# A graph network on one core: a ring of sixteen gathered rows with later freeing, table building moved between engines and stages

**Profiler page.** One profiled execution on the slowest core, in us unless ns is written; L12 is line 12 of the kernel. 1 busy time (PEld: TensorE's weight loads), 2 busy tenths in 40 slices (PEclk: granted clock), 3 DMA queues, 4 the chain that ended last, 5 costly groups with the idle time before them and its releaser, 6 DMA issues. The chain is left out here.

```text
span 4135.2 us, 68983 instructions
## 1 busy us (share of the span) xinstructions
PE 2920.0 (71%) x12429; PEld 1620.3 (39%) x12430; DVE 2572.0 (62%) x4950; ACT 1769.8 (43%) x3868; POOL 2876.1 (70%) x2928
## 2 busy tenths in 40 slices
PE   7688801588888666766557776866778891888878
PEld 6455500356666243444334443432222340222224
DVE  9799905667777674444544445756667761666665
ACT  1122200466666563444334444324555550555554
POOL 7777777477666467777777777676777765777760
PEclk9899955799999885667766677888999995999999
DMA  3222101566555153333343333325766711676763
GB/s 112 85 91 94 56 9 33 174 177 176 173 171 172 37 151 100 104 104 103 102 135 103 102 104 103 77 55 170 205 204 203 205 61 50 192 205 203 206 181 115
DMA packets 211010, 527.37 MB, mean 128 GB/s; under 512 B 63734, under 2 KB 71038, under 8 KB 210492
## 3 DMA queue, kind: packets, MB, share of 16 engines
q0 software_dynamic: 157600, 413.73, 34.7%
q1 hardware_dynamic: 53314, 112.45, 8.4%
HBM read 482.49 MB, written 43.49 MB: 127 GB/s over the span
## 5 line engine op out<-in xcount | busy, mean ns | idle before, releaser
L1545 PE MATMUL g_part<-g_rows,g_hot 128*128 x3328 | 1512.1, 593 | 612.7 <-SPq L1459 519.7
L1527 DVE TENSOR_TENSOR k_acc<-k_acc,g_part 128x256 f32 (+1 forms) x1664 | 920.3, 553 | 731.9 <-PE g_part L1545 597.6
L1545 PEld LDWEIGHTS g_part<-g_rows,g_hot 128*128 128x128 f32 x3328 | 709.1, 234 | 1415.2 <-issue 1351.6
L1480 ACT ACTIVATE g_rows<-g_rows,k_rec 128x256 f32<-128x256 f32 (+1 forms) x1176 | 680.7, 579 | 829.7 <-DMA g_rows<-hidden_scaled,g_index 279.7
L1496 POOL DMA_INDIRECT g_rows<-x,g_index x784 | 763.5, 974 | 276.8 <-issue 186.2
L1159 POOL DMA_INDIRECT at_rows<-h_table,at_index x392 | 412.5, 1052 | 215.2 <-issue 112.1
L1184 ACT ACTIVATE at_rows<-at_rows,gat_att 128x128 f32<-128x128 f32 x1176 | 386.4, 391 | 213.4 <-PE at_part L1214 174.8
L1496 POOL DMA_INDIRECT g_rows<-x_scaled_w,g_index x392 | 379.3, 968 | 130.7 <-issue 94.8
L1496 POOL DMA_INDIRECT g_rows<-hidden_scaled,g_index x392 | 380.1, 970 | 125.1 <-issue 88.6
L631 POOL DMA_INDIRECT edges_by_dst<-fr_records,f_dst_slots x392 | 377.1, 962 | 119.5 <-issue 117.7
L1210 PE MATMUL at_part<-at_rows,at_hot 128*128 x832 | 355.9, 509 | 108.0 <-SPq L1148 86.3
(11 more groups left out here) (400 smaller groups left out, 3536.5 us busy)
## 6 DMA issues: line engine op xcount, KB each, us to landing
f_rows<-low_rows SPq DMA_DIRECT2D x28, 896.0 KB
x<-n_out SPq DMA_DIRECT2D x75, 256.0 KB, 3.6
n_x<-x SPq DMA_DIRECT2D x50, 256.0 KB, 3.3
g_rows<-x,g_index POOLq DMA_INDIRECT x784
f_x_in<-in_x SPq DMA_DIRECT2D x25, 256.0 KB, 2.7
h_table<-f_h SPq DMA_DIRECT2D x25, 256.0 KB
gat_h_all<-h_table SPq DMA_DIRECT2D x5, 1280.0 KB, 18.3
n_x<-in_x SPq DMA_DIRECT2D x25, 256.0 KB
```

Of the source, the lines that this page charges most:

```text
L1480: act.activation(rows[:, n, :], rows[:, n, :], ACT.Copy, scale=col(rec[:, :, R_W], g * BT + (h * BT + n))).then_inc(weighed, 1)
L1527: dve.tensor_tensor(here, here, part[u % RING][:, 0:width].unsqueeze(1), ALU.add).then_inc(added, 1)
L1545: pe.matmul(part[u % RING][:, 0:width], hot[:, u % (2 * HOTS), :], rows[:, bass.ds(place[n], 1), :].rearrange("p o f -> p (o f)"), start=T ...
```

**Old kernel.**

| what | value |
| --- | --- |
| time, median of 3 runs | 4145.84 us (4133.84 to 4146.42) |
| the profiled execution, its own time / span | 4136.99 us / 4135.2 us |
| PE, DVE, ACT, POOL busy | 2920.0, 2572.0, 1769.8, 2876.1 us |
| stage mx | 662.3 to about 753 us |
| `attention_sums`, first to last gather issued | 755.1 to 1350.8 us |
| g1, g2: first to last gather issued | 1552.2 to 2049.8 us, 2083.9 to 2583.2 us |
| g3, g4: first gather issued, last of g4 | 2799.7 us, 3503.8 us, 4011.4 us |
| n1: stage's first transfer, first VectorE instruction | 1437.4 us, 1444.2 us |
| ScalarE, one weighing of 128x512 f32 | mean 722 ns |
| granted TensorE clock, in g1, in `attention_sums` | 0.67, 0.99 |

**Reference program.**

```python
# layer 0: attention over the edges, 4 heads of 128
h = (x @ W).reshape(n, 4, 128)
alpha = leaky_relu(a_src[src] + a_dst[dst] + a_edge)
att = softmax_over_edges_of_each_dst(alpha)
out = segment_sum(h[src] * att[:, :, None], dst)        # then batch norm
# layer 1: two convolutions of width 256 and 512 (summed at width 256)
out = segment_sum(h[src] * norm[:, None], dst)
# layer 2: sum of x[src] * edge_weight by dst, width 512
# layer 3: support[dst] * edge_weight summed by src, width 512
```

**Change tried.** The ring of rows in `attention_sums` and `aggregate` has sixteen places in place of eight, with one semaphore for each, and `LAG` is 8 in place of 3: ScalarE may come to tile j when the pairs of tile j - 8 are summed, and the gather of tile j + 8 is freed then. The building of a pair table moves into a class, `PairTable`. Of its rows three are now written by ScalarE, and an addition that VectorE did is done by a small matmul. The table by source is built at the start of `gat_output`, not in `attention_weights`. In `attention_weights` the selection for the destination table comes after the `same` and `top` steps; GpSimd's clearing of `acc` is gone and ScalarE does it with one activation, between its copy of `R_LOCAL` and its wait for `ends_turned`.

```diff
-LAG = 3
+LAG = BT
+class PairTable:
+    def mark(self, dve):
+        at, pair = self.k.columns[0:NT, :], self.w.pair
+        upto, some, less, late = (pair[:, i, self.here] for i in range(4))
+        dve.tensor_scalar(self.marks[0][:, 0:TILES], at[:, 0:TILES], upto, None, ALU.is_ge)
+        dve.tensor_scalar(self.marks[1][:, 0:TILES], at[:, 0:TILES], upto, less, ALU.is_ge, ALU.mult)
+        dve.tensor_scalar(self.marks[2][:, 0:EC], at[:, 0:EC], late, some, ALU.is_ge, ALU.mult).then_inc(self.marked, 1)
+    def sums(self, pe):
+        pe.wait_ge(self.marked, 1)
+        for i, width, first in ((1, TILES, 1), (0, TILES, None), (2, EC, 2 * BT + 1 - LAG)):
+            last = pe.matmul(self.banks[i][:, 0:width], self.k.ones[0:NT, :], self.marks[i][:, 0:width],
+                             start=True, stop=first is None)
+            if first is not None:
+                last = pe.matmul(self.banks[i][:, 0:width], self.k.ones[0:1, :], self.k.columns[0:1, first:first + width],
+                                 start=False, stop=True)
+            last.then_inc(self.summed, 1)
+    def needs(self, dve):
+        dve.wait_ge(self.summed, 1)
+        dve.tensor_scalar(self.need, self.banks[1][0:ROWS_T, 0:TILES], float(EC), None, ALU.min).then_inc(self.needed, 1)
+    def rows(self, act):
+        act.wait_ge(self.needed, 1)
+        act.copy(self.table[T_NEED:T_NEED + 1, 0:TILES], self.need[T_NEED:T_NEED + 1, :])
+        act.wait_ge(self.summed, 3)
+        act.copy(self.table[T_NODES:T_NODES + 1, 0:TILES], self.banks[0][T_NODES:T_NODES + 1, 0:TILES])
+        act.copy(self.table[T_DONE:T_DONE + 1, 0:EC], self.banks[2][T_DONE:T_DONE + 1, 0:EC]).then_inc(self.told, 1)
...
# attention_weights
-                pool.memset(acc[:, :, :], 0.0).then_inc(filled, 1)
-                pe.wait_ge(marked, 1)
-                for key, banks in enumerate(((p_tab, p_ends, p_carry), p_t)):
-                    for i in range(3):
-                        last = pe.matmul(banks[i][:, 0:TILES_PAD], k.ones[0:NT, :], marks(i, key), start=True, stop=True)
-                    last.then_inc(summed, 1)
+                pairs.sums(pe)
-                pe.wait_ge(tabled, 2)
+                pairs.rows(act)
                 evict(0, rec[:, 0:EC, :].bitcast(I32), R_ROW).then_inc(evicted_act, 1)
...
                 act.copy(rec[:, 0:TILES, R_LOCAL], p_t[2][:, 0:TILES]).then_inc(evicted_act, 1)
+                act.activation(acc[:, :, :], k.ones[:, 0:1].unsqueeze(2).broadcast_to([P, NT + 1, ACCW]), ACT.Copy,
+                               scale=0.0).then_inc(filled, 1)
                 act.wait_ge(ends_turned, 1)
...
-                for key, (table, banks) in enumerate(((dst_table, (p_tab, p_ends, p_carry)), (src_table, p_t))):
-                    dve.wait_ge(summed, key + 1)
-                    ...
-                selection(dve, k, sel, base, most[:, 0, 0:TILES], R).then_inc(chosen, 1)
+                pairs.mark(dve)
...
                 c.run(dve.tensor_tensor(top[:, :, :], edge_z, own_z, ALU.max))
+                pairs.needs(dve)
+                dve.wait_ge(pairs.needed, 1)
+                selection(dve, k, sel, base, pairs.need, R).then_inc(chosen, 1)
...
                 last.then_inc(scanned, 1)
+                pairs.places(dve)
# attention_sums; aggregate alike, with its own width and table
-        rows = s.sb("rows", [P, BT, F])
+        rows = s.sb("rows", [P, 2 * BT, F])
-        gathered = [s.sem(f"gathered{n}") for n in range(BT)]
+        gathered = [s.sem(f"gathered{n}") for n in range(2 * BT)]
-                            rows[:, n, :], None, h_table,
-                            bass.IndirectOffsetOnAxis(index[:, h, n:n + 1], 0)).then_inc(gathered[n], 16)
+                            rows[:, h * BT + n, :], None, h_table,
+                            bass.IndirectOffsetOnAxis(index[:, h, n:n + 1], 0)).then_inc(gathered[h * BT + n], 16)
-                        act.wait_ge(gathered[n], g * 16 + (h + 1) * 16)
+                        act.wait_ge(gathered[h * BT + n], g * 8 + 16)
-                act.sem_inc(freed, BT - LAG)
+                act.sem_inc(freed, 2 * BT - LAG)
# gat_output
                 product.begin(pe)
+                pairs.sums(pe)
...
+                pairs.mark(dve)
+                pairs.needs(dve)
+                pairs.places(dve)
                 dve.wait_ge(constant, 32)
...
+                pairs.rows(act)
```

More of the change, by code:

```diff
@@ L835, in selection, with __init__, places @@
     return last
-def attention_weights(nc, k, w, by_dst, node_rows, rec, att, acc, dst_table, src_table, background):
+class PairTable:
+    def __init__(self, k, s, w, key, table, banks, marks, need, place):
+        self.k, self.w, self.here, self.table = k, w, slice(key, key + 1), table
+        self.banks, self.marks, self.need, self.place = banks, marks, need, place
+        self.marked, self.summed, self.needed, self.told, self.placing = (
+            s.sem("pt_" + n) for n in ("marked", "summed", "needed", "told", "placing"))
+    def mark(self, dve):
[22 more added lines that the diff above has]
+        act.copy(self.table[T_DONE:T_DONE + 1, 0:EC], self.banks[2][T_DONE:T_DONE + 1, 0:EC]).then_inc(self.told, 1)
+    def places(self, dve):
+        dve.wait_ge(self.needed, 1)
+        dve.tensor_scalar(self.place, self.need[T_PLACE:T_PLACE + 1, :], float(2 * BT - 1), None, ALU.add).then_inc(self.placing, 1)
+        dve.wait_ge(self.placing, 1)
+        return dve.tensor_scalar(self.table[T_PLACE:T_PLACE + 1, 0:TILES], self.place, 2 * BT - 1, None, ALU.bitwise_and)
@@ L845, in attention_weights @@
+def attention_weights(nc, k, w, by_dst, node_rows, rec, att, acc, dst_table, background):
     R, LAST = ROWS_T, SPAN - 1
@@ L853, in attention_weights @@
         whole_f, frac_f, some = s.sb("whole_f", [NT, 3, 2]), s.sb("frac_f", [NT, 2]), s.sb("some", [NT, 2])
-        late = s.sb("late", [NT, 2])
-        number, upto = s.sb("number", [NT, 2]), s.sb("upto", [NT, 2])
-        passed, minus = s.sb("passed", [NT, 2, TILES_PAD]), s.sb("minus", [NT, P])
+        number = s.sb("number", [NT, 2])
+        passed, minus = s.sb("passed", [NT, TILES]), s.sb("minus", [NT, P])
         base, sel = s.sb("base", [P, SPAN // P]), s.sb("sel", [R, SPAN // P, TILES])
@@ L865, in attention_weights @@
         low, high = top, s.sb("high", [R, HEADS, SPAN])
[L868 to L875, removed]
         p_edge = s.ps("p_edge", [P, F])
@@ L888, in attention_weights @@
         constant = s.sem("constant")
-        numbered, ranked, marked, summed, tabled, chosen = (s.sem(n) for n in (
-            "numbered", "ranked", "marked", "summed", "tabled", "chosen"))
+        numbered, ranked, chosen = (s.sem(n) for n in ("numbered", "ranked", "chosen"))
+        pairs = PairTable(k, s, w, 0, dst_table, (p_tab, p_ends, p_carry), (passed, high[0:NT, 0, :], high[0:NT, 1, :]),
+                          most[:, 0, 0:TILES], most[T_PLACE:T_PLACE + 1, 1, 0:TILES].bitcast(I32))
         SEEN = 3
@@ L940, in spread @@
                     if counts:
-                        last = pe.matmul(p_t[c % 4][:, 0:TILES], minus[:, :], passed[:, 0, 0:TILES], start=False, stop=True)
+                        last = pe.matmul(p_t[c % 4][:, 0:TILES], minus[:, :], passed[:, :], start=False, stop=True)
                     last.then_inc(turned, 1)
@@ L1031, in _ @@
                 dve.tensor_tensor(number[:, :], number[:, :], some[:, :], ALU.mult).then_inc(numbered, 1)
-                dve.tensor_scalar(late[:, :], whole_f[:, 0, :], float(LAG), None, ALU.add)
-                c.run(dve.scalar_tensor_tensor(some[:, :], frac_f[:, :], 0.0, some[:, :], ALU.is_gt, ALU.mult))
+                dve.tensor_scalar(w.pair[:, 3, :], whole_f[:, 0, :], float(LAG), None, ALU.add)
+                dve.scalar_tensor_tensor(w.pair[:, 2, :], frac_f[:, :], 0.0, some[:, :], ALU.is_gt, ALU.mult)
+                c.run(dve.scalar_tensor_tensor(w.pair[:, 1, :], frac_f[:, :], 0.0, some[:, :], ALU.is_gt, ALU.mult))
+                dve.tensor_scalar(w.pair[:, 2, :], w.pair[:, 2, :], -1.0, None, ALU.mult)
                 dve.scalar_tensor_tensor(base[:, :], k.pf[:, 0:SPAN // P], float(SPAN // P), k.columns[:, 1:1 + SPAN // P],
@@ L1038, in _ @@
                 dve.wait_ge(ranked, 1)
[L1039 to L1045, removed]
-                for key, (table, banks) in enumerate(((dst_table, (p_tab, p_ends, p_carry)), (src_table, p_t))):
-                    dve.wait_ge(summed, key + 1)
[L1048 to L1056, removed]
-                selection(dve, k, sel, base, most[:, 0, 0:TILES], R).then_inc(chosen, 1)
+                c.run(dve.tensor_tensor(w.pair[:, 0, :], number[:, :], p_tab[0:NT, 0:2], ALU.add))
+                pairs.mark(dve)
                 dve.wait_ge(loaded, 16)
@@ L1180, in half @@
                         act.sem_inc(freed, 1)
-                        act.wait_ge(gathered[n], g * 16 + (h + 1) * 16)
+                        act.wait_ge(gathered[h * BT + n], g * 8 + 16)
```

(30 more changed lines are left out.)

**After the run.** Change in run time: -2.6%.

The changed kernel took 4031.9 us (median of 8 runs, 4026.0 to 4038.9) against 4140.2 us before (8 runs, 4133.8 to 4146.4). The ratio is 0.9736 with a 95% interval of 0.9725 to 0.9747, so the change saved about 109 us. The forecast was 4072 us with a range of 4048 to 4100: the direction was right, the gain that it forecast (74 us) too small by a third.

What follows compares the result with a forecast made beforehand. The prediction took GpSimd's gathers to set the pace in all five aggregations and VectorE to set the end of stage mx. Its terms, 52 + 14 + 9 - 1 = 74 us saved, gave 4072 us, range 4048 to 4100.

Steps and rivals of the forecast that it cites:

- With eight tiles of slack TensorE's hiccups should no longer reach the gathers: In attention_sums: ScalarE's 172.5 us of waiting for TensorE, three tiles back, would stop delaying gathers; 52 us counted.
- Busy 412.5 plus about 128 us makes 540 us; I count 52: In attention_sums: gather busy time plus the idle time of g1 and g2 gives 540 us in place of 596; 52 counted.
- The rival, gathers that stretch under denser traffic: In attention_sums: gathers grow from 1.05 to 1.35 us, 118 us lost, about 4190 us; slower by over 0.3% had chance 0.02.
- g3 and g4, "I count 14": In g3 and g4: eight more places cover the wait while VectorE clears acc, much of 21 us extra idle; 14 us saved.
- Stage mx, "I count 9": In stage mx: scans start about 15 us earlier, ScalarE's clearing gives back some 5 us; 9 us saved.
- gat_output, "1 us lost": In gat_output: the new table work, 7 us, fits beside the first load; 1 us counted as lost.
- g1 and g2, nothing to gain: In g1 and g2: GpSimd idles only 0.33 us per gather, the fixed issue gap, so the longer ring brings nothing.

**Why the gain came out at 109 us and not 74.**

**The main cause of the measured outcome** is the slack between ScalarE and TensorE in attention_sums, eight tiles in place of three. With it alone (the lead, by which the gathers run ahead of ScalarE, still 5 tiles) attention_sums took 525.6 us; with three tiles of slack and the gathers up to 13 ahead it took 607.1 us, as before the change; with both at the new values 521.8 us. The mechanism can be read in the waits. Before, ScalarE stood 172.5 us waiting for sums of TensorE three tiles back, while TensorE in turn waited 86.3 us for rows that ScalarE had still to weigh. Neither was full: TensorE had 493 us of work in 597, ScalarE 387. Why three tiles are too few is argued and not shown: TensorE takes its tiles in pairs, a semaphore step by SyncE lies between the two, and some tiles must be summed twice. After, the wait for TensorE is 14.9 us and the gathers set the pace.

**"With eight tiles of slack TensorE's hiccups should no longer reach the gathers": right.** The prediction called the gathers the pacemaker already before, though. They were not. In the kernel before, with half of VectorE's one-hot instructions left out (0.69 us each, they build the matrices by which TensorE sums), the gathers were busy 23 us less, and attention_sums still took 607.0 us; the same edit in the changed kernel took 8.3 us from the gathers and 7.9 us from the stage. So the step that failed is this sum of gather time: it described a stage whose pace the loop between ScalarE and TensorE set, and when the slack took that loop out of the way, the gathers were shorter and closer together than the sum had them.

**"Busy 412.5 plus about 128 us makes 540 us; I count 52": the term that was mis-sized, 85.3 us measured.** The 33 us that it lacks are these. The busy time of the gathers was taken as fixed; it fell by 20.2 us, because 68 gathers and not 118 were held by VectorE. Another 4 us were taken off (56 to 52) for gathers that might stretch. The idle time between gathers fell by 63.5 us and not 56: its floor was read off g1 and g2 (131 and 125 us), whose sums hold a wait of 11.5 and 5.0 us ahead of the first gather, and the gap between two gathers is 0.30 us, not 0.33. And from the start of the last gather to the next stage it took 9.8 us in place of 11.4.

The forecast time missed by 40 us (4072 against 4031.9). Some 6 us of that are in no term: it was counted down from 4145.8 us, the median of three runs, where eight runs have 4140.2 us.

**The rival, gathers that stretch under denser traffic: wrong in sign.** It said that they would grow from 1.05 to 1.35 us. Traffic rose from 183 to 212 GB/s and the mean gather shortened from 1052 to 1001 ns. What lengthens a gather here is neither bytes nor queue but a one-hot instruction of VectorE (0.69 us, two operands in SBUF) in flight when it begins: this held for all 118 gathers over 1.0 us before and all 68 after, each ended 0.81 to 0.86 us after that instruction had, and leaving out half of these instructions took 70 of the 118 away.

Why fewer coincide now stays open. With 145 us of one-hot work in 596 about 95 of 392 gathers would begin within it by chance (an estimate from those two numbers), and 134 did; after, it would be about 111, and 91 did. So before, something brought the two together. It is not that a released gather was held: of the 77 that followed a gap over 0.35 us only 11 began beside a one-hot instruction, of the gathers right behind them 38, where chance gives 19. The number of long gathers goes down with the number of such gaps: 118 with 77 gaps; 82 with 46, at slack 3 and a lead of up to 13; 69 with 5, at slack 8 and lead 5; 68 with 2 in the changed kernel.

The Trainium skill's page "SBUF — State Buffer", section "Who interferes with whom", says that a VectorE instruction with two SBUF inputs contends with a GpSimd instruction that reads SBUF, and that one with at most one SBUF input, outside certain modes, does not. The trace agrees on the first point for the one-hot instructions (118 of 134 gathers begun behind one were long, none of 258 others), and on the second for the additions from PSUM, beside which none was long. The section also infers that a `tensor_tensor` does not stall descriptor generation, the work that GpSimd does to issue a DMA. The one-hot instructions are `tensor_tensor` and did hold the gathers, so here the measurement decides against it.

**g3 and g4, "I count 14": right in size, 16.4 us measured; the reason only in part.** The prediction gave it to the eight more places, which should cover the wait while VectorE clears `acc`. That wait was there, 7.0 us in g3 and 6.9 us in g4, each after eight gathers, and is gone in the changed kernel. But it is the slack that took it away. With three tiles of slack and the gathers up to 13 ahead it only moved behind the sixteenth gather, 6.1 and 5.3 us, and g3 and g4 took 1338.2 us (1335.5 before); with eight tiles of slack and a lead of 5, gaps of 3.0 us in all were left above the fixed 0.30 us, and they took 1324.2 us. (Traces of the same code differ by 3 to 4 us in g3 and g4.) The start of g4 in the kernel before, in the changed kernel, and with slack 3 and the longer lead (timeline, GpSimd):

```profile
3512.61 0.95 POOL L1496 DMA_INDIRECT g_rows<-x,g_index  x1 [0.30 <-issue]
3520.45 0.94 POOL L1496 DMA_INDIRECT g_rows<-x,g_index  x1 [6.89 <-ACTq L1478]
```

```profile
3400.82 0.98 POOL L1521 DMA_INDIRECT g_rows<-x,g_index  x1 [15.33 <-ACTq L1503]
...
3410.87 0.94 POOL L1521 DMA_INDIRECT g_rows<-x,g_index  x1 [0.30 <-issue]
3412.12 0.95 POOL L1521 DMA_INDIRECT g_rows<-x,g_index  x1 [0.30 <-ACTq L1503]
3413.37 1.43 POOL L1521 DMA_INDIRECT g_rows<-x,g_index  x1 [0.30 <-issue]
```

```profile
3521.66 0.95 POOL L1521 DMA_INDIRECT g_rows<-x,g_index  x1 [0.30 <-issue]
3527.94 0.95 POOL L1521 DMA_INDIRECT g_rows<-x,g_index  x1 [5.33 <-issue]
```

While VectorE clears `acc` and TensorE can't begin, ScalarE may now weigh eight tiles and not three, and TensorE works them off afterwards. Gathers that merely lie ready don't help, because ScalarE and TensorE must still go through them within three tiles of each other.

**Stage mx, "I count 9": right, 11.0 us measured.** The records did land last, at 676.1 us, and the scans started 13.9 us earlier in the stage, where 15 were expected. The clearing on ScalarE did hold the end of the stage up, by 3.3 us and not 5, as it took 11.6 us and not 14. With GpSimd clearing again the stage took 86.3 us: about 4.5 us were the clearing's, 6.5 the tables'.

**gat_output, "1 us lost": nothing lost.** The stage n1, the first pass over node tiles, lasted 114.8 us both times. **g1 and g2, nothing to gain: right**; they took 1247.5 and 1250.0 us.

**What to carry to other kernels.**

Where two engines hand the same buffers to each other, the slack between them and the depth of the loads ahead are two numbers; when the waits of the engine that uses the loaded data are for the other engine and hardly ever for a DMA, raise the slack first, for deeper prefetch brought nothing here while the slack was three. Read the floor of an issue loop from its smallest gap and shortest instruction, not from another stage's sum, which holds start-up waits. A busy time can be partly waiting in disguise: sort one instruction's lengths by what its neighbour was doing when it began.

**What the hardware showed that was not expected.**

An indirect gather on GpSimd lasts 0.94 to 0.96 us (at most 0.99, in two of the traces) when it starts beside nothing or beside VectorE's addition from PSUM. When it starts while a VectorE instruction with two SBUF inputs (0.69 us) has been in flight for more than about 0.05 us and still has over 0.15 us to go, it is held until that one is done: in attention_sums of all eight traces the 623 gathers over 1.0 us each ended 0.81 to 0.86 us after the VectorE instruction, and took up to 1.47 us. The VectorE instruction itself kept its 0.68 to 0.77 us. GpSimd's clearing of 13624 columns (11.5 us) turned VectorE's cast of 25x2 numbers from 0.16 us into 10.86 us, before the change and again when the clearing was put back; the cast ended with the clearing, while a `tensor_tensor` of the same 25x2 numbers just ahead of it, beside the same clearing, took 0.13 us. ScalarE writes the same columns in 11.56 us, and VectorE's scans beside it kept their 1.19 us.
